# Three turns in flight in two one-head attention layers, and spread matmuls in pairs in three many-head layers

## What was changed

Two parts. `one_head` is unrolled in Python, and each turn is spread over three slots: queries, keys and values in slot s, scores and softmax of turn s-1, probabilities times values and output projection of turn s-2, sum of turn s-3 on VectorE. `xnT` gets two buffers; `kT` is made on ScalarE instead of VectorE; the output bias is three bfloat16 parts that sum to it, one matmul of three rows against ones.

On VectorE a slot of `one_head` now runs: sum into `X` of turn s-3, maximum of the scores of turn s-1, norm of turn s+1, statistics of turn s-3, probabilities of turn s-1, values of turn s, mask of turn s-3.

In `many_heads` the constants for the spread are permuted by sixteen DMAs (issued in the first experts stage), so that group g holds four neighbouring heads and its spread needs only rows 32g to 32g+31. Spread items are issued in pairs, alternating between the two row groups and the two banks. The order of the items changes with that, and the values' and the output's head order.

```diff

+    for g in range(GROUPS):
+        rows = slice(32 * g, 32 * g + 32)
+        for w in range(4):
+            eng.dma_start(part(c.w("spread"))[rows, w, g, :, :], part(c.ins["small"][:, at:at + width])[rows, w, :, g, :]
+                          ).then_inc(c.spread_in, 16)
     eng.dma_start(c.raw_by_key[:, :], c.ins["mask2"].rearrange("o (b k) -> k (o b)", k=KEYS), allow_slow_non_contiguous=True
                   ).then_inc(c.by_key_in, 16)
 
...
+++ one_head, ScalarE, unrolled (replaces slot(...) in the hardware loop)
+            for s in range(TURNS + 2):
+                t = s - 2
+                if runs(t):
+                    act.wait_ge(p_turned, t + 1)
+                    if t:
+                        act.wait_ge(pv_done, t)
+                    nc.scalar.activation(PT[:, :], P_T[0:KEYS, :], ACT.Copy).then_inc(pT_made, 1)
+                t = s
+                if runs(t):
+                    act.wait_ge(turned, t + 1)
+                    if t >= 2:
+                        act.wait_ge(s_done if masked else q_done, t - 1)
+                    nc.scalar.activation(xnT[:, t % 2, :], X_T[:, :], ACT.Copy).then_inc(xnT_made, 1)
+                t = s - 1
+                if runs(t):
+                    act.wait_ge(maxed, t + 1)
+                    if t:
+                        act.wait_ge(pn_made, t)
+                    for b in range(QUAD):
+                        src = scored if masked else SCORES
+                        done = nc.scalar.activation(P[:, b, :], src[:, b * KEYS:(b + 1) * KEYS], ACT.Exp, scale=scale,
+                                                    bias=neg_max[:, b:b + 1], accum_out=sums[:, b:b + 1])
+                    done.then_inc(exped, 1)
+                t = s - 2
+                if runs(t):
+                    act.wait_ge(pv_done, t + 1)
+                    if t:
+                        act.wait_ge(o_done, t)
+                    nc.scalar.activation(OT[:, :], PV[:, :], ACT.Copy).then_inc(oT_made, 1)
+                t = s
+                if runs(t):
+                    act.wait_ge(k_done, t + 1)
+                    if t:
+                        act.wait_ge(s_done, t)
+                    if masked:
+                        nc.scalar.activation(kT[:, :], K_BANK[:, 0:WK], ACT.Identity, bias=c.w("L1_bk")).then_inc(kT_made, 1)
+                    else:
+                        nc.scalar.activation(kT[:, :], K_BANK[:, 0:WK], ACT.Copy).then_inc(kT_made, 1)
+                        act.wait_ge(q_done, t + 1)
+                        nc.scalar.activation(qT[:, :], Q_BANK[:, :], ACT.Identity, bias=c.w("L0_bq")).then_inc(q_made, 1)
+++ one_head, TensorE
+            for s in range(TURNS + 2):
+                t = s - 2
+                if runs(t):
+                    pe.wait_ge(pn_made, t + 1)
+                    if t:
+                        pe.wait_ge(pT_made, t)
+                    for b in range(QUAD):
+                        done = nc.tensor.transpose(P_T[0:KEYS, b * S:(b + 1) * S], Pn[:, b, :], c.w("ident"))
+                    done.then_inc(p_turned, 1)
+                t = s - 1
+                if runs(t):
+                    pe.wait_ge(xnT_made if masked else q_made, t + 1)
+                    pe.wait_ge(kT_made, t + 1)
+                    if t:
+                        pe.wait_ge(s_read if masked else exped, t)
+                    for b in range(QUAD):
+                        query = (xnT[:, t % 2, :] if masked else qT)[:, b * S:(b + 1) * S]
+                        done = nc.tensor.matmul(SCORES[:, b * KEYS:(b + 1) * KEYS], query, kT[:, b * KEYS:(b + 1) * KEYS],
+                                                start=True, stop=True)
+                    done.then_inc(s_done, 1)
+                t = s
+                if runs(t):
+                    if t:
+                        pe.wait_ge(xnT_made, t)
+                    for b in range(QUAD):
+                        pe.wait_ge(normed, t * QUAD + b + 1)
+                        done = nc.tensor.transpose(X_T[:, b * S:(b + 1) * S], xn[:, b, :], c.w("ident"))
+                    done.then_inc(turned, 1)
+                t = s - 2
+                if runs(t):
+                    pe.wait_ge(pT_made, t + 1)
+                    if masked:
+                        pe.wait_ge(val_in[t % 2], 16 * (t // 2 + 1))
+                    else:
+                        pe.wait_ge(v_made, t + 1)
+                    if t:
+                        pe.wait_ge(oT_made, t)
+                    for b in range(QUAD):
+                        done = nc.tensor.matmul(PV[:, b * S:(b + 1) * S], V[:, t % 2, b, :], PT[:, b * S:(b + 1) * S],
+                                                start=True, stop=True)
+                    done.then_inc(pv_done, 1)
+                t = s
+                if runs(t):
+                    pe.wait_ge(ctx_in[t % 2], 16 * (t // 2 + 1))
+                    if t:
+                        pe.wait_ge(kT_made, t)
+                    nc.tensor.matmul(K_BANK[:, 0:WK], c.w(n + "_wk"), ctxT[:, t % 2, :], start=True, stop=True).then_inc(k_done, 1)
+                    if not masked:
+                        if t:
+                            pe.wait_ge(v_made, t)
+                        for b in range(QUAD):
+                            done = nc.tensor.matmul(V_BANK[0:KEYS, b * D:(b + 1) * D], ctxT[:, t % 2, b * KEYS:(b + 1) * KEYS],
+                                                    c.w("L0_wv"), start=True, stop=True)
+                        done.then_inc(v_done, 1)
+                        pe.wait_ge(xnT_made, t + 1)
+                        if t:
+                            pe.wait_ge(q_made, t)
+                        nc.tensor.matmul(Q_BANK[:, :], c.w("L0_wq"), xnT[:, t % 2, :], start=True, stop=True).then_inc(q_done, 1)
+                t = s - 2
+                if runs(t):
+                    if t:
+                        pe.wait_ge(added, t)
+                    else:
+                        pe.wait_ge(bo_made, 1)
+                    nc.tensor.matmul(RESULT.rearrange("p (b d) -> p b d", b=QUAD), c.ones16[0:3, :],
+                                     bo_parts[:, :].unsqueeze(1).broadcast_to([3, QUAD, D]), start=True, stop=False,
+                                     skip_group_check=True)
+                    pe.wait_ge(oT_made, t + 1)
+                    for b in range(QUAD):
+                        done = nc.tensor.matmul(RESULT[:, b * D:(b + 1) * D], OT[:, b * S:(b + 1) * S], c.w(n + "_wo"),
+                                                start=False, stop=True, skip_group_check=True)
+                    done.then_inc(o_done, 1)
--- many_heads
-        if own:
-            LEAD = (None, None, None, Q[0], Q[2], K[0], K[2], K[3])
-            TRAIL = (X_T, QUERIES, KEYS_, VALUES, Q[1], Q[3], K[1], None)
-        else:
-            LEAD = (None, None, K[0], K[1], K[2], K[3], Q[2], None)
-            TRAIL = (KEYS_, X_T, QUERIES, VALUES, Q[0], Q[1], Q[3], None)
-        ORDER = [item for pair in zip(LEAD, TRAIL) for item in pair if item]
+
+        MADE = ((QUERIES,), (KEYS_,), (Q[0], Q[1]), (Q[2], Q[3]), (VALUES,), (K[0], K[1]), (K[2], K[3]), ())
+        LEAD = (X_T, None, None, Q[1], Q[3], None, K[1], K[3])
+        TRAIL = (QUERIES, KEYS_, Q[0], Q[2], VALUES, K[0], K[2], None)
+        IN_SIDE, IN_PROJ = [X_T, KEYS_, Q[0], Q[2], K[0], K[2]], [QUERIES, Q[1], Q[3], VALUES, K[1], K[3]]
+        ORDER = [X_T] + [item for items in MADE for item in items]
         NTH = {item: k for k, item in enumerate(ORDER)}
         SPREAD_ORDER = [item for item in ORDER if item in Q + K]
         NTH_SPREAD = {item: k for k, item in enumerate(SPREAD_ORDER)}
         WHOLE_ORDER = [item for item in ORDER if item in (QUERIES, KEYS_)]
         NTH_WHOLE = {item: k for k, item in enumerate(WHOLE_ORDER)}
-        IN_SIDE, IN_PROJ = [item for item in LEAD if item], [item for item in TRAIL if item]
         ITEMS = len(ORDER)
         FROM_KEYS = max(NTH[KEYS_], NTH[VALUES])
         ctx_in = Tally(sem("ctx_in"), 16)
@@ -1976,9 +1968,11 @@
...
-                        nc.vector.tensor_tensor(out[:, b % 2, half * HALF:(half + 1) * HALF, :], by_head[:, :, 0:DH],
-                                                rcp[:, u % 2, :].unsqueeze(2).broadcast_to([S, HALF, DH]), ALU.mult
-                                                ).then_inc(out_made.sem, 1)
+                        nc.vector.tensor_tensor(
+                            out[:, b % 2, :, :].rearrange("q (g j) d -> q j g d", g=GROUPS)[:, 2 * half:2 * half + 2, :, :],
+                            by_head[:, :, 0:DH].rearrange("q (i g) d -> q i g d", g=GROUPS),
+                            rcp[:, u % 2, :].rearrange("q (i g) -> q i g", g=GROUPS).unsqueeze(3).broadcast_to([S, 2, GROUPS, DH]),
+                            ALU.mult).then_inc(out_made.sem, 1)
...
+            def bank_free(slot, item):
+                bank = IN_SIDE if item in IN_SIDE else IN_PROJ
+                if slot is not FIRST:
+                    if bank.index(item):
```

(172 more changed lines are left out.)

145 lines of the change are left out of this document (25 added, 120 removed).

## The computation

```python
x = x + L0_xattn(ctx, ctx, norm(x))        # one head: q, k, v projected, softmax(q k^T / sqrt(128)) v, Wo, bias
x = x + experts0(norm(x))
x = x + L1_xattn(norm(x), ctx, ctx, masks) # one head: only k projected; + log(cell_mask) + log(seq_mask); values = ctx; Wo, bias
x = x + L1_ffn(norm(x))                    # fake-quantised
x = x + L2_xattn(norm(x), ctx, mask)       # 16 heads of 8, key mask
h = norm(x); h = h + attention(norm(h))    # 16 heads of 8, self-attention over 128 tokens
x = x + h + top_two_experts(norm(h))
x = x + L3_xattn(norm(x), ctx, ctx, mask)  # 16 heads of 8, a mask per (query, key)
x = x + L3_ffn(norm(x))
```

## Where the time went without the edit

| | before |
|---|---|
| median of 3 runs | 2046.86 us (2041.92 to 2054.04) |
| profiled execution | 2045.05 us, span 2043.2 us |
| TensorE / VectorE / ScalarE busy | 1620.4 / 1485.1 / 1190.0 us |
| mean granted TensorE clock | 0.864 |

### Its profile

How to read it: one execution, slowest core, us unless ns; L and a number is a source line. 1 busy time by engine, 2 the same in 40 slices (tenths; PEclk the granted TensorE clock), 3 DMA queues, 4 the chain that set the end, 5 groups by cost and what they waited for, 6 DMA issues and landing times. The chain is left out here.

```text
span 2043.2 us, 48123 instructions
## 1 busy us (share of the span) xinstructions
PE 1620.4 (79%) x17107; PEld 1046.2 (51%) x17114; DVE 1485.1 (73%) x3617; ACT 1190.0 (58%) x2306; POOL 148.2 (7%) x164
## 2 busy tenths in 40 slices
PE   5759999999999786408999989995169849999555
PEld 4546666666665553104566546663158625665323
DVE  5577778787787436887777679985469776666678
ACT  3365555555555323874777667773168736666376
POOL 0000000000000000000000000003746600000000
PEclk9959999999999555759999989996579979999755
DMA  7119900000000100000003000000122230000000
GB/s 250 41 28 199 179 1 0 0 0 0 0 0 0 54 24 0 1 0 11 12 12 94 2 2 3 3 3 20 53 67 76 59 103 11 12 12 2 1 11 31
DMA packets 74968, 70.21 MB, mean 34 GB/s; under 512 B 8672, under 2 KB 65890, under 8 KB 74411
## 3 DMA queue, kind: packets, MB, share of 16 engines
q1 hardware_dynamic: 70063, 57.47, 11.9%
q0 software_dynamic: 4544, 8.47, 1.3%
q10 hardware_dynamic: 192, 1.98, 0.3%
HBM read 40.16 MB, written 28.66 MB: 34 GB/s over the span
## 5 line engine op out<-in xcount | busy, mean ns | idle before, releaser
L931 PE MATMUL banks<-E_XT,arena 128*128 (+1 forms) x1536 | 375.1, 381 | 7.8 <-ACTq L851 7.8
L861 ACT ACTIVATE E_H<-E_h 128x512 f16<-128x512 f32 x256 | 161.3, 630 | 225.2 <-DVE E_h L889 225.2
L889 DVE SCALAR_TENSOR_TENSOR E_h<-banks,E_act_out 128x512 f32<-128x512 f32 x256 | 176.1, 688 | 108.5 <-ACT E_act_out L870 101.6
L951 PEld LDWEIGHTS banks<-arena,E_H 128*128 128x128 f16 x3072 | 188.7, 98 | 73.6 <-DVE E_H L895 28.5
L951 PE MATMUL banks<-arena,E_H 128*128 128x128 f16 x3072 | 213.4, 219 | 7.7 <-DVE E_H L895 7.6
L931 PEld LDWEIGHTS banks<-E_XT,arena 128*128 128x128 f16 x1536 | 140.1, 98 | 130.9 <-ACTq L851 7.9
L1992 DVE TENSOR_REDUCE X_neg_max<-banks 128x8 f32<-128x960 f32 x128 | 148.0, 1156 | 46.3 <-PE banks L2173 45.9
L895 DVE SCALAR_TENSOR_TENSOR E_H<-E_h,E_H 128x512 f16<-128x512 f32 x256 | 174.3, 681 | 0.0
L870 ACT ACTIVATE E_act_out<-banks 128x512 f32<-128x512 f32 x256 | 148.3, 579 | 0.1
L1899 ACT ACTIVATE X_PT<-banks 120x1024 f32<-120x1024 f32 x64 | 65.5, 1024 | 56.2 <-PE banks L2192 56.2
L1645 PE MATMUL banks<-wide,G_WT_down 128*128 128x512 f32 x48 | 23.8, 638 | 80.2 <-DVE wide L1600 80.2
(11 more groups left out here) (406 smaller groups left out, 3700.8 us busy)
## 6 DMA issues: line engine op xcount, KB each, us to landing
by_expert<-wide SPq DMA_DIRECT2D x1, 16770.0 KB, 97.5
E_xt<-by_expert SPq DMA_DIRECT2D x39, 130.0 KB, 2.2
wide<-results SPq DMA_DIRECT2D x8, 512.0 KB, 5.0
L_ctxT<-in_ctxT SPq DMA_DIRECT2D x16, 240.0 KB, 2.6
X_ctxT<-in_ctxT SPq DMA_DIRECT2D x16, 240.0 KB, 2.6
X<-in_x SPq DMA_DIRECT2D x4, 512.0 KB, 4.8
arena<-in_L_ffn_w_gate SPq DMA_DIRECT2D x8, 256.0 KB, 3.1
arena<-in_L_ffn_w_up SPq DMA_DIRECT2D x8, 256.0 KB, 3.8
```

The source lines that it names most:

```text
L861: nc.scalar.activation(H[:, u % 2, 0, :], h[:, u % 2, :], ACT.Copy, scale=H_UP).then_inc(h_high.sem, 1)
L889: nc.vector.scalar_tensor_tensor(out=h[:, t % 2, :], in0=c.bank[2 + t % 2][:, :], scalar=1 / (X_UP * W_UP), in1=act_out[:, t % 2, :], op0= ...
L931: last = nc.tensor.matmul(bank[:, :], W[:, e, w_part, at:at + 128], XT[:, x_part, bass.ds(turn.i * TOK, TOK)], start=(k == 0), stop=(k == 2))
L951: last = nc.tensor.matmul(c.bank[6 + e % 2][:, b * D:(b + 1) * D], H[:, u % 2, h_part, b * S:(b + 1) * S], W[:, e % E, w_part, D_COLS + f ...
```

## Measured

Run time went down by 3.7%.

The kernel after takes 1972.72 us (median of 4 runs, 1971.93 to 1978.17) against 2047.03 us before (also 4 runs): a ratio of 0.9634, 95% interval 0.9615 to 0.9653, or 74 us less.

The account below looks back on a forecast made before the run. TensorE was taken as the limit: half clock and waits in the second one-head layer, busy nearly throughout in the many-head stages. Savings 32 + 10 + 27 = 69 us off 2046.9 give 1978, stated as 1985 us, range 1945 to 2020.

Parts of the forecast that it names:

- Second one-head layer: Second one-head layer: three turns in flight overlap the waits and the bias becomes one bfloat16 pass; eight turns save about 32 us.
- the turn, put at 9 us: Second one-head layer: a turn falls from 13.2 to 9 us, with full clock for part of the stage.
- First one-head layer: First one-head layer, clock already 0.93, eight turns about 84 us: shorter bias and overlap save 1.2 us a turn, 10 us.
- the overlap: First one-head layer: overlapping waits of neighbouring turns, together with the shorter bias, save about 1.2 us a turn.
- The bias: Second one-head layer: the float32 bias product, 2.07 us a turn, becomes one bfloat16 pass at a quarter of its cost.
- The pairs of spread matmuls: Three many-head stages: pairs on different rows cost half, 1.8 us per slot, 43 us in all, counted as 27 us.
- the self-attention was counted with caution: Self-attention stage: VectorE busy 46.17 of 51 us, one reason the pairs' 43 us were counted as 27.
- The rival to the forecast: Pairs do not overlap, waits stall TensorE 24 us, straight-line one-head code wins nothing: about 2070 us; chance of slower 0.03.

## Afterwards

### Why the total was right and its parts were not

The kernel went from 2047.0 to 1972.7 us, 74 us less, inside the forecast range of 1945 to 2020 us and near the forecast's sum of 69 us saved. That the sum came so near is luck, as errors cancelled in it: it had 42 us for the two one-head layers, which gave 76, and 27 us for the many-head stages, which gave nothing. The main cause of the outcome is the new schedule of the one-head layers: with those changed alone and the many-head stages left as they were, the kernel took 1972.5 us, all of the gain.

**Second one-head layer, forecast 32 us, measured 51.** The mechanism was right: with three turns in flight the waits between neighbouring turns overlap, and the clock rises. The term that was mis-sized is the turn, put at 9 us because the full clock was expected for only part of the layer; it took 6.26 us at a clock of 1.00 from the first steady turn to the last. The 32 us do not follow from the 9 either: eight turns of 13.25 less nine of 9 (one more for draining) leave 25 us; with the measured 6.26 the same sum gives 50. About half of the 7.0 us that a turn lost hangs on the clock, an estimate from these runs: with the old schedule and spare matmuls in its waits, the clock went from 0.53 to 1.00 and the turn from 13.3 to 10.4 us; with the old schedule and only the loop written out, single turns took 8.9 us at a clock of 0.87 and 12.4 us at 0.65. The rest, from 8.9 to 6.3 us, came with the third turn in flight and what goes with it (the key copy on ScalarE, the new order on each engine), which were not run apart. What is left of waiting is 1.32 us a turn for the copy of O^T, which stands behind four exponentials in ScalarE's order. The Trainium skill, page "TensorE: Matmul & The Clock Gate", in Part 1 under "What's actually happening", has the throttled state as the default, with activity releasing it. The trace agrees in direction: 0.53 before, 1.00 with spare matmuls.

**First one-head layer, forecast 10 us, measured 25.** The step that failed is the overlap: the shorter bias and the overlap together were credited with 1.2 us a turn, and the turn was read from stage bounds (84 us for eight turns, start and end included). The sums into `X` stand 9.4 us apart before and 6.6 after, at full clock in both: 2.8 us a turn. TensorE was busy 46.01 of 56.60 us before, so there was waiting to overlap, and 33.00 of 33.00 us after. The steps between are measured: writing out the loop gives 9.0 us, three turns with the float32 bias 7.3, the bfloat16 bias 6.6. So the third turn and the new order bring 1.7 us, the bias 0.7 and the loop 0.4.

**The bias, forecast as 1.5 us a turn of the second layer at half clock.** It is hidden where TensorE waits: put back in float32, it left the second layer's turn at 6.26 us, cost 0.7 us a turn in the first, where TensorE never waits, and 8 us in all (1980.3 against 1972.7 us).

**The pairs of spread matmuls, forecast 27 us of a possible 43, measured none.** The forecast took two spread matmuls on different rows of the array (a pair) to cost as much as one. Three steps of that term failed. A pair is not half price: four spread matmuls of 480 columns took 0.82 us with all rows and 0.51 us in pairs, 1.2 us a slot where 1.8 were counted. Of these, 0.7 us came back as waits for ScalarE's copy of O^T, which the longer spread matmuls cover when all else is the same: TensorE waited 3.0 us in three slots with pairs and 0.9 with all rows in the same order (2.6 before, in the old order). And the stages begin slower, at a lower clock. With pairs, the beginning of the key-mask stage ran at a clock of 0.80 and took 70.7 us, and the first slot of the self-attention at 0.64 and took 28.4 us; the same order with all rows ran at 0.92 and 1.00 and took 65.8 and 23.5 us. One step held: the self-attention was counted with caution, as VectorE is nearly full there (busy 18.71 of 20 us), and its steady slot stayed at 23.7 us against 23.6. In the steady state a slot is 0.7 us shorter with the key mask and with the pair mask. The key-mask stage loses that again at its beginning (228.3 us before, 228.7 after), and the self-attention becomes 5.0 us longer (200.5 and 205.5). From the top-two experts to the end of the pair mask 2.3 us are left of the gain, as its first slot is longer too (29.4 against 28.1 us). The Trainium skill, page "TensorE: Matmul & The Clock Gate", Part 3, has small matmuls on different row groups run concurrently; the trace agrees, with less gain than half. Its page "TensorEngine Tiling (Array Packing)", section "PSUM Bottleneck", says that tiling speeds up TensorE but not the evacuation of PSUM, the copying out of its results; the waits for the copy of O^T agree.

**The rival to the forecast** (pairs that do not overlap, and straight-line code that stalls on loading, 2070 us) did not come: the pairs do overlap, and written-out loops made the old schedule faster, 2026.3 against 2045.5 us.

What stays open: why the clock is lower with 32 rows; the 4.9 us at each of the two beginnings are from single traces, though the mean clock of every execution agrees (0.885 to 0.888 with all rows, 0.873 to 0.876 with pairs). With all rows in the first two slots of each stage and pairs after, the kernel took 1967.0 us; that these 6 us are a gain over the kernel after is likely, but not settled by the times. The order of the items alone seems to shorten a slot by 0.2 to 0.3 us with either mask and to lengthen it by 0.3 in the self-attention.

### What to carry to other kernels

Read a turn from the distance between two equal instructions in the steady state, not from the length of a stage, and at the clock that was granted there: a waiting chain at half clock can pay twice when it is shortened, once for the waits and once for the clock. Before making TensorE's filler cheaper, look at what it covers: a matmul between a product and the one that needs the product's copy fills the wait for that copy, and what is saved on it can come back as waiting. When two parts of a change are summed, measure one alone, as a good total can hide two wrong terms.

### What the runs showed that was not expected

Writing out a hardware loop, with nothing else changed, took 0.4 us off each turn of 9.4 us at full clock, and in the half-clock layer the clock rose in some turns: 19 us in all. The busy share does not tell the clock: in the second one-head layer it was 0.53 with TensorE busy 83% (67.85 of 82 us) before and 1.00 with 75% (27.89 of 37 us) after. Busy time itself is longer at half clock; counted in matmuls, TensorE did 218 in the 82 us and 202 in the 37. And between two kernels with the same order of instructions the clock fell from 0.92 to 0.80 when the spread matmuls used 32 rows of the array instead of 128, with TensorE busy 96% and 94% of the stretch; in the first slot of the self-attention it fell from 1.00 to 0.64, with TensorE busy 81% and 88%.
